# Splitting one sample tile and the last layout of a DLRM tower

### What is the reference?

```python
# ids: 512 x 32; 32 tables with 1000 to 12500 rows of 256 floats; dense_ctx: 512 x 16
e = stack([tbl_f[ids[:, f]] for f in range(32)], axis=1)      # 512 x 32 x 256
dots = einsum('bnd,bmd->bnm', e, e)
z = dots[:, iu, ju]                                           # 496 pairs i < j
h = concatenate([z, dense_ctx], axis=1)                       # 512 x 512
h = maximum(h @ W_top1 + b_top1, 0)                           # 512 x 512
h = maximum(h @ W_top2 + b_top2, 0)                           # 512 x 256
y = h @ W_top3                                                # 512 x 1
```

### Which lines change?

The third tile of 128 samples (blocks 8 to 11) becomes two of 64. Its blocks keep the unpaired form of the dot products; the tiles in the paired form are the same blocks as before, with new numbers. In the loop over the blocks, a second transposing step ahead of the dot products is now left out one or two blocks behind any tile but the last two. The last tile is laid out in two parts: 14 of its 16 groups after the first part of the last pair copies, the other 2 after the second part and after layer 3 of the tile ahead, into the other `laid_ps` bank; each is added by its own instruction. The two ReLUs of layer 2 of the tile ahead of the last go from VectorE to ScalarE.

```diff
@@ -68,10 +68,10 @@
 COLS = UPPER // QUARTERS
 
 
-TILE_BLOCKS = (4, 4, 4, 2, 2)
+TILE_BLOCKS = (4, 4, 2, 2, 2, 2)
 TILES = len(TILE_BLOCKS)
 
-PAIRED = (0, 3, 4)
+PAIRED = (0, 4, 5)
 FIRST_BLOCK = tuple(sum(TILE_BLOCKS[:t]) for t in range(TILES + 1))
 
 EARLY_PARTS = (12, 14, 16, 18, 20, 22)
@@ -211,6 +211,14 @@
             return h2_ps[0:1, n2 * P:n2 * P + tile_samples(t)]
 
 
+        def laid_part(t, part):
+            if t < last:
+                return laid_ps[t % 2], 0, TILE_BLOCKS[t] * BLOCK_GROUPS
+            early = (TILE_BLOCKS[t] - 1) * BLOCK_GROUPS + LAST_SPLIT
+            return (laid_ps[t % 2], 0, early) if part == 0 else (
+                laid_ps[1 - t % 2], early, TILE_BLOCKS[t] * BLOCK_GROUPS)
+
+
         def before1(t):
             return t * n1
 
@@ -365,20 +373,21 @@
                 if end >= LAST_SPLIT:
                     last_one.then_inc(dots_done, 1)
 
-            def lay_out(t):
-
-                pe.wait_ge(pairs_ready, FIRST_BLOCK[t + 1] + (1 if t == last else 0))
+            def lay_out(t, part=0):
+
+
+                pe.wait_ge(pairs_ready, FIRST_BLOCK[t + 1] + part)
                 if t >= 2:
 
                     pe.wait_ge(z_ready, t - 1)
-                groups = TILE_BLOCKS[t] * BLOCK_GROUPS
-                wide = COLS * groups
+                bank, begin, end = laid_part(t, part)
+                wide = COLS * (end - begin)
                 for s in range(GROUP):
                     for q in range(QUARTERS):
                         first = (s % DUO * UPPER if t in PAIRED else 0) + q * COLS
                         last_one = nc.tensor.matmul(
-                            laid_ps[t % 2][q * FIELDS:(q + 1) * FIELDS, s * wide:(s + 1) * wide],
-                            ident[:, s * FIELDS:(s + 1) * FIELDS], pairs[t % 2][:, first:first + COLS, 0:groups],
+                            bank[q * FIELDS:(q + 1) * FIELDS, s * wide:(s + 1) * wide],
+                            ident[:, s * FIELDS:(s + 1) * FIELDS], pairs[t % 2][:, first:first + COLS, begin:end],
                             start=True, stop=True)
                 last_one.then_inc(laid, 1)
 
@@ -398,7 +407,7 @@
                     else:
 
                         pe.wait_ge(h1_ready, before1(t))
-                    pe.wait_ge(z_ready, t + 1)
+                    pe.wait_ge(z_ready, t + 1 + (1 if t == last else 0))
                     if t == last:
                         pe.wait_ge(xt_ready, len(STEPS))
                 for c in range(COLS):
@@ -465,7 +474,7 @@
 
             for b in range(BLOCKS - 1):
                 more = turn_next(b)
-                if b <= TILE_BLOCKS[0] or b % TILE_BLOCKS[0] in (0, 3):
+                if not any(b - FIRST_BLOCK[t + 1] in (1, 2) for t in range(last - 1)):
 
                     more = more and turn_next(b)
                 for half in range(2):
@@ -498,8 +507,9 @@
             last_dots(5, LAST_SPLIT)
             layer2(last - 1, 1, all_chunks)
             last_dots(LAST_SPLIT, BLOCK_GROUPS)
-            lay_out(last)
+            lay_out(last, 0)
             layer3(last - 1)
+            lay_out(last, 1)
             for n in range(n1):
                 layer1(last, n)
             for half in (all_chunks[:n1 // 2], all_chunks[n1 // 2:]):
@@ -617,6 +627,14 @@
                         half, h = divmod(piece, HALVES)
                         copy_later(quarter, h, half * P // 2, P // 2).then_inc(later_ready, 1)
 
+
+            act.wait_ge(biases_loaded, 2 * 16)
+            act.wait_ge(l3_done, last - 1)
+            for n in range(n2):
+                act.wait_ge(l2_done, before2(last - 1) + n2)
+                nc.scalar.activation(h2[:, n, 0:tile_samples(last - 1)], h2_out(last - 1, n),
+                                     mybir.ActivationFunctionType.Relu, bias=b2_sb[:, n:n + 1]).then_inc(h2_ready, 1)
+
         @block.vector
         def _(dve):
             def one_hot(i):
@@ -659,19 +677,20 @@
                 dve.wait_ge(lower_kept, b + 1 + (1 if first else 0))
                 nc.vector.copy_predicated(to, mask[:, :, UPPER:, :], source[:, :, UPPER:, :]).then_inc(pairs_ready, 1)
 
-            def add_dense(t):
-
-                dve.wait_ge(laid, t + 1)
+            def add_dense(t, part=0):
+
+                dve.wait_ge(laid, t + 1 + part)
                 if t == 0:
                     dve.wait_ge(dense_loaded, 16)
                 if t >= 2:
 
                     dve.wait_ge(l1_done, before1(t - 1))
+                bank, begin, end = laid_part(t, part)
                 samples = tile_samples(t)
-                to = z[t % 2][:, :, 0:samples].rearrange("p c (s g) -> p s c g", s=GROUP)
-                source = laid_ps[t % 2][:, 0:COLS * samples].rearrange("p (s c g) -> p s c g", s=GROUP, c=COLS)
+                to = z[t % 2][:, :, 0:samples].rearrange("p c (s g) -> p s c g", s=GROUP)[:, :, :, begin:end]
+                source = bank[:, 0:COLS * GROUP * (end - begin)].rearrange("p (s c g) -> p s c g", s=GROUP, c=COLS)
                 context = dense_sb[:, COLS * tile_start(t):COLS * (tile_start(t) + samples)].rearrange(
-                    "p (s c g) -> p s c g", s=GROUP, c=COLS)
+                    "p (s c g) -> p s c g", s=GROUP, c=COLS)[:, :, :, begin:end]
                 nc.vector.tensor_tensor(to, source, context, ALU.add).then_inc(z_ready, 1)
 
             def relu1(t):
@@ -739,8 +758,8 @@
             relu1(last - 1)
             keep_pairs(BLOCKS - 1, 0, LAST_SPLIT)
             keep_pairs(BLOCKS - 1, LAST_SPLIT, BLOCK_GROUPS, BLOCKS % 2)
-            relu2(last - 1)
-            add_dense(last)
+            add_dense(last, 0)
+            add_dense(last, 1)
             store_y(last - 1)
             relu1(last)
             relu2(last)
```

### What did one profiled run look like?

The page is one execution under the profiler, slowest core; times in us unless marked ns, Lnnn a source line. Parts: engine busy times, 40 slices in busy tenths (PEclk is TensorE's granted clock), DMA queues, the critical chain, the costliest instruction groups (busy, mean ns, idle before and its releaser), DMA issues.

```text
span 150.2 us, 5691 instructions
## 1 busy us (share of the span) xinstructions
PE 138.4 (92%) x2470; PEld 116.9 (78%) x2470; DVE 62.9 (42%) x150; ACT 78.2 (52%) x195; POOL 101.9 (68%) x110
## 2 busy tenths in 40 slices
PE   5999999999999999999999979799967899799974
PEld 5788888888888889878987758698745699688863
DVE  0588988887777324222133211133011122232452
ACT  3746989698977143892325872233883131123200
POOL 4777877777777777777777777777777777771000
PEclk9999999999999999999999999999999999999999
DMA  3989999988997963333334333434333333332000
GB/s 92 267 210 387 367 344 310 264 296 224 336 396 212 409 183 107 109 107 106 110 105 111 104 108 110 111 103 114 108 110 107 110 102 108 104 109 67 2 4 1
DMA packets 11066, 24.91 MB, mean 166 GB/s; under 512 B 3105, under 2 KB 4001, under 8 KB 10786
## 3 DMA queue, kind: packets, MB, share of 16 engines
q0 software_dynamic: 4992, 13.64, 30.4%
q1 hardware_dynamic: 6050, 10.92, 22.5%
HBM read 24.54 MB, written 0.00 MB: 163 GB/s over the span
## 4 chain that ended last, share of the span: by engine, by line
PE 81%; DMA 7%; issue 4%; POOL 3%; DVE 2%; SPq 1%; ACT 1%; DVEq 0%
PE dots_ps L349 19%; PE turned_ps L294 15%; PE dots_ps L313 15%; PE laid_ps L313 15%; PE h_ps L391 13%; DMA x<-tables,rows_sb 5%; POOL x L280 3%; PE laid_ps L379 2%; DMA row_of_sb<-row_of 2%; PE h_ps L425 1%; DVE pairs L658 1%; ACT xt L542 1%; DVE pairs L660 1%; PE turned_ps L391 1%; PE dots_ps L391 0%
## 5 line engine op out<-in xcount | busy, mean ns | idle before, releaser
L280 POOL DMA_INDIRECT x<-tables,rows_sb x104 | 101.2, 973 | 32.8 <-issue 26.5
L542 ACT COPY xt<-turned_ps 128x256 f32<-128x256 f32 x90 | 28.8, 380 | 44.2 <-PE turned_ps L294 44.1
L294 PE MATMUL turned_ps<-ident,x 128*128 128x128 f32 x208 | 32.9, 281 | 4.1 <-DMA x<-tables,rows_sb 3.4
L349 PE MATMUL dots_ps<-xt 128*32 128x32 f32 (+1 forms) x1536 | 33.5, 208 | 2.1 <-issue 1.9
L349 PEld LDWEIGHTS dots_ps<-xt 128*32 128x32 f32 (+1 forms) x1536 | 28.4, 119 | 8.5 <-issue 7.0
L294 PEld LDWEIGHTS turned_ps<-ident,x 128*128 128x128 f32 x208 | 23.0, 141 | 9.2 <-DMA x<-tables,rows_sb 3.2
L629 DVE TENSOR_SCALAR hot<-picks_sb,row_of_sb 128x512 fp32r<-128x512 int16 x48 | 23.0, 508 | 9.2 <-PE laid_ps L313 3.2
L658 DVE COPY_PREDICATED pairs<-kept_sb,dots_ps 128x128 f32<-128x128 int32 (+3 forms) x17 | 6.3, 369 | 45.2 <-PE dots_ps L349 42.9
L566 ACT CAST high<-loads 128x512 fp32r<-128x512 f32 x24 | 15.3, 636 | 6.6 <-DMA loads<-picked 6.1
L636 DVE TENSOR_TENSOR low<-h_ps,high 128x512 fp32r<-128x512 f32 x24 | 16.3, 680 | 1.0 <-ACT h_ps L570 1.0
L391 PE MATMUL h_ps<-z,loads 128*128 128x128 f32 (+1 forms) x176 | 16.0, 255 | 0.4 <-issue 0.4
(11 more groups left out here) (45 smaller groups left out, 80.4 us busy)
## 6 DMA issues: line engine op xcount, KB each, us to landing
loads<-picked SPq DMA_DIRECT2D x24, 256.0 KB, 4.8
x<-tables,rows_sb POOLq DMA_INDIRECT x104, 3.7
pairs<-zeros SPq DMA_DIRECT2D x2, 512.0 KB, 6.1
dense_sb<-dense SPq DMA_DIRECT2D x1, 1024.0 KB, 9.7
loads<-w SPq DMA_DIRECT2D x1, 1024.0 KB
picks_sb<-picks SPq DMA_DIRECT2D x6, 128.0 KB, 5.5
loads<-w SPq DMA_DIRECT2D x1, 512.0 KB
rows_in<-rows SPq DMA_DIRECT2D x1, 92.0 KB, 6.3
```

The costliest lines, as they stand in the source:

```text
L280: nc.gpsimd.indirect_dma_start(x[:, g % X_SLOTS, :], None, tables, bass.IndirectOffsetOnAxis(rows_sb[:, g:g + 1], 0)).then_inc(gathered[g ...
L294: last_one = nc.tensor.transpose(turned_ps[i % 2][:, to:to + P], x[:, g % X_SLOTS, h * P:(h + 1) * P], ident[:, :])
L349: last_one = nc.tensor.matmul(bank[u * wide:(u + 1) * wide, g * wide:(g + 1) * wide], ins, ins, start=(h == 0), stop=(h == HALVES - 1))
L542: return nc.scalar.copy(xt[:, :, begin:begin + BLOCK, o * QUAD:(o + 1) * QUAD], source.rearrange("p (h s f) -> p h s f", h=HALVES, f=QUAD))
```

### How fast was the old version?

| what | value |
|---|---|
| median of 3 runs | 151.23 us |
| time of the profiled execution | 151.98 us |
| its span | 150.2 us |
| TensorE matmuls busy | 138.4 us (92%) |
| TensorE weight loads busy | 116.9 us (78%) |
| GpSimd busy (issuing gathers) | 101.9 us (68%) |
| ScalarE busy | 78.2 us (52%) |
| VectorE busy | 62.9 us (42%) |
| gather issues, each | 0.97 us, 104 of them |
| granted TensorE clock, 10 us to the end | 1.00 |

### What was predicted before the run?

The prediction took TensorE, working almost without a gap after a gather releases it at 128.75 us, to bound the kernel. Gains of 0.84 us there and 0.15 in the tail took 1.0 off 151.2, giving 150.2 us, range 149.7 to 151.0.

### What happened to the run time?

The edit saved 0.66% of the run time.

The changed kernel takes 150.61 us (median of 20 runs, 149.58 to 151.72), against 151.80 us for the kernel before, timed beside it (20 runs, 150.54 to 154.93). The ratio is 0.9934, with a 95% interval of 0.9915 to 0.9954: 0.66% less, or 1.0 us of 151.80 (0.7 to 1.3). By the bound of 2% that is "within 2%"; it is faster by more than its uncertainty.

What follows compares the result with a forecast made beforehand.

Steps and rivals of the forecast that it cites:

- Term 1: After TensorE's last wait, half of layer 2 and of layer 3 for a 128-sample tile drops out: 0.84 us less.
- TensorE stays the limit: Behind the 128.75 us wait, remaining gathers were issued early enough, so TensorE sets the pace and the 0.84 us counts.
- the last gather came in time: Among the gathers behind TensorE's wait, the last landed about 2 us before its turn.
- work taken from TensorE ahead of the gather that releases it at 128.75 us only lengthens that wait: At TensorE's wait ending at 128.75 us: work saved before it gains nothing, work saved after it counts.
- Term 2: From last pair copies to layer 1 of the last tile: about 1.15 us where 1.29 stood, 0.15 us gained.
- ReLUs on ScalarE come in time: At the end of layer 2, ScalarE is free, so its ReLUs are ready for layer 3; no separate size given.
- The rival: ReLU table load of 1.28 us between layers 2 and 3, with slow activations and late gather: 151.8 us; no separate chance.

### Why was the prediction right in its sum and wrong in two of its terms?

The prediction was 150.2 us, 1.0 us less than before, with a range of 149.7 to 151.0. The median measured was 150.61 us, against 151.80 for the kernel before, and the change 1.0 us (0.7 to 1.3), by a ratio of 0.9934. In a later set of runs the changed kernel was 0.99% faster (0.7 to 1.3%).

**The main cause.** The gain has two parts of about equal size. With the third tile of 128 samples split in two and nothing else, the kernel was 0.44 us faster (0.0 to 0.9); with the last tile laid out and added in two parts and the ReLUs of the tile ahead on ScalarE, and nothing else, 0.41 us (-0.1 to 0.9); their sum of 0.85 fits the 1.0 of both. The first interval barely leaves zero out and the second holds it, so the places rest on the traces. In the tail, the time from the last pair copy to layer 1 of the last tile fell from 1.29 to 0.87 us, and every trace with these changes has 0.87, within 0.01. Ahead of it, TensorE used to reach the first gather of the last block after the gather had landed; with the split it is there 0.6 to 1.2 us too early and waits (0.30 with more work put ahead of the wait).

**Term 1, half a tile less behind the last wait: 0.84 us predicted, about 0.4 measured.** The reasoning was that layers of 64 samples in place of 128 shorten TensorE's way, and that direction held. The step that failed is "TensorE stays the limit". It does not: in all six traces with the split TensorE waits for the first gather of the last block. Four useless transposes put ahead of this wait cost 0.06 us, the same four behind it 0.48 us, by medians with overlapping intervals; from the transpose of that gather to layer 1 the trace has 11.40 us in the first case and 11.82 in the second. I had looked whether the last gather came in time, about 2 us early as I put it (by the trace 3.5: issued at 134.60 us, landed 2.8 us later, transposed at 140.88), and not at the first of the last six, which TensorE met 4.43 us behind its issue in the kernel before, while such a gather takes 3.3 to 4.1 us to land. With the split the transpose starts 3.4 to 4.2 us behind that issue, so 0.2 to 1.0 us was all that could be had against that trace, whatever TensorE saved.

**The step "work taken from TensorE ahead of the gather that releases it at 128.75 us only lengthens that wait" held at most for the one trace that I read.** In it TensorE had caught up with the gathers at 128.8 us at full clock. The mean granted clock is below 0.99 in 73 of 75 timed runs with the tile of 128 samples, and in 5 of 68 with that tile split. In a second trace of the kernel before, TensorE waited 1.90 us for a gather at 111 to 113 us, the granted clock was 0.57 and 0.58 from 114 to 118 us, that is the level of 1.2 GHz in place of 2.4 for most of that stretch, and the layout of the large tile took 1.94 us and not 1.08. By the Trainium skill, in "TensorE: Matmul & The Clock Gate", the section on the HAM clock gate, the gate sets the clock to one of these two levels by how busy TensorE has been; the trace agrees, with 1.00 from 112 to 114 us, 0.57 and 0.58 behind it, and 1.00 again from 118. From 114 us to the end of that trace there was no wait for a gather, so there was none at 128.75 us to take up work saved ahead of it. The kernel before with 16 useless transposes between its dot products from 105 to 116 us was 0.55 us faster (0.1 to 1.0), at a clock of 0.999 or 1.0 in 10 of 12 runs. Against this stands that the second trace, at the lower clock, was of an execution of 151.13 us, less than the 151.98 of the first at full clock: that the lower clock costs time is shown by the timed runs only, not traced step by step. The split moves the layout and the layers of blocks 8 and 9 forward into this stretch, and that this is what keeps the clock up is argued; shown is that it is up in 63 of 68 runs. How much of its 0.4 us comes from the clock and how much from the shorter way stays open: filling alone (0.55 us) and splitting alone (0.44) differ by less than their intervals.

**Term 2, the tail: 0.15 us predicted, 0.42 measured.** The forecast was that most of the last tile would be laid out and added ahead, and that 1.15 us would stay behind the last copies where 1.29 stood: the rest of the first layout (about 0.25, as what the sum leaves for it), layer 3 (0.20), the second layout (0.5) and a small add (0.2). Measured were 0, 0.20, 0.29 and 0.37. The first layout ran beside the second part of the copies and ended with it. The second layout, 32 matmuls with 8 columns, took 0.29 us; no row stood behind my 0.5. From its end to layer 1 are 0.37 us, with an add of 0.19 in them, and I had counted the add alone. The large add was not ahead, as I had told it: it began at 142.18 us, behind the last copy at 142.12, and cost nothing because TensorE was busy with layer 3 and the second layout meanwhile. The sum of 0.87 us (with rounding) replaces 1.29. That ReLUs on ScalarE come in time was right: they end at 141.61 us and layer 3 starts at 142.12. With them back on VectorE the stretch took 1.37 us, and the kernel was 0.5 us faster than before in place of 1.0: the tail's gain was gone.

**The rival, a table load for ReLU of 1.28 us in front of the second layout.** It did not occur: there is one load of 1283 ns, at the start, in both kernels. By the Trainium skill, in "ScalarE: Activation LUTs", the section on table sets, copy and relu are fillers of every set, so that going from one to the other loads nothing; the trace agrees.

The sum was right by luck: one term was too large by 0.4 us and the other too small by 0.3. It was not the sum of well-sized parts.

### What carries over to other kernels?

Where an engine works behind a stream of gathers, shortening its work gains only up to the landing of the next gather that it will meet: measure, for each gather left, how far behind its issue it is used, and compare that with how long gathers take to land. Before trusting a wait in one trace as the place where all earlier work is absorbed, look at the recorded clock of the other runs; here the profiled execution had a clock that 73 of 75 timed runs of such kernels did not have, and filler work ahead of that place was worth 0.55 us (0.1 to 1.0). When a dependent step is cut in two so that most of it runs ahead, see that nothing that now stands in front of the second part waits for the busy engine: with two ReLUs on VectorE the cut was worth nothing.

### What did the runs show of the hardware?

- A single wait of TensorE of 1.90 us stood ahead of a granted clock of 0.57 and 0.58 in the two stretches from 114 to 118 us; one of 2.57 us, in the kernel with the tail changes alone, ended in a stretch at 0.59 (112 to 114 us) and was followed by 0.50 from 114 to 118. Four waits of 0.51 to 0.71 us, between 109 and 118 us of the first trace, and one of 1.50 us at 124 to 126 us in the second trace of the changed kernel were not followed by such a fall.
- 32 matmuls into four groups of 32 partitions took 0.65 us with 64 columns each, 0.60 with 56 and 0.29 with 8, that is 9 ns for one: the time fell far less than the columns.
- From 80 us on, a gather of 128 rows of 1 KB took 2.7 us from issue to landing at the least and 4.9 at the most, on a stream that issues one every 1.25 us and does not wait for TensorE. With the median at 2.7 to 3.2, it is the late ones that decide what TensorE meets.
- Two activations of 128x64 from PSUM on ScalarE took 0.52 us together, two of the same shape on VectorE 0.47.
